# Reflectors multiplied up and the first layer norm moved into the root loops of an eigenvector merge, the last stage overlapped, and row buffers cleared by GpSimd

## What was changed

The first norm becomes passes of ScalarE, one in each of the first four levels; the few operations for the reciprocal root stay on VectorE, in level 3. The reflector blocks no longer wait for the eigenvectors: their product is built by TensorE with ScalarE's copies, in levels 1 to 4 behind the second and third turn of each level, and at the end of level 4 it is multiplied into `vt2`, so that the level's last turn gives the finished vectors. The last stage projects first and applies W1 after it, which leaves out its transposes; each group has its own norm, scaling and stores, while TensorE has the next group. GpSimd clears `rows`, and clears `vt` after the first four transposes of the LSTM's result.

In the last stage below, of TensorE, lines without a sign are kept or context; the lines that it drops are those of L694 to L753 above.

```diff
+def reflector_steps():
+    low = range(NT - 1, 0, -1)
+    steps = {lv: [] for lv in range(len(LEVELS))}
+    steps[1] = [("gram", p) for p in range(NT)] + [("start", p) for p in range(NT)]
+    for r in range(6):
+        steps[2 if r < 3 else 3] += [("square", p) for p in range(NT)] + [("grow", p) for p in range(NT)]
+    steps[3] += [("across", p) for p in range(NT)] + [("block", p) for p in range(NT)]
+    for pb in low:
+        steps[4] += [("front", pb)] + [("apply", pb, t) for t in range(pb, NT)]
+    steps[4] += [("front", 0)] + [("finish", t) for t in range(NT)]
+    steps[4] += [("flip", t) for t in range(NT)] + [("merge", t) for t in range(NT)]
+    return steps
...
+def copied_before(lv, n):
+    steps = REFLECTORS[lv]
+    if lv < 4:
+        return max([i + 1 for i in range(n) if steps[i][1] == steps[n][1]], default=0)
+    return max([i + 1 for i in range(n) if steps[i][0:1 + (steps[n][0] == "apply")] != steps[n][0:1 + (steps[n][0] == "apply")]], default=0)
...
-            pool.wait_ge(back_ps, B)
+            pool.wait_ge(back_ps, NT)
             pool.memset(vt, 0.0).then_inc(vt_clear, 1)
+            pool.wait_ge(state_ready, 2 * len(STEPS_L))
+            pool.memset(rows[:], 0.0).then_inc(rows_clear, 1)
+            for p in range(NT):
+                pool.wait_ge(refl_sb, R_BASE[1] + p + 1)
+                pool.tensor_tensor(lap[:, p, P:2 * P], lap[:, p, 0:P], ltm[:, 0, 0:P], ALU.mult).then_inc(refl_low, 1)
...
-            act.wait_ge(var_ready, 1)
+            def first_norm(lv):
+                tiles = [(b, t, stat[:, :, NT * b + t:NT * b + t + 1]) for b in range(B) for t in range(NT)]
+                if lv == 0:
+                    act.wait_ge(x1_in, 1)
+                    for n, (b, t, m) in enumerate(tiles):
+                        if n >= NT:
+                            act.wait_ge(x1_link, n - 3)
+                        act.activation(vrow[:, t * D:(t + 1) * D], xs[:, b, t, :], ACT.Copy, accum_out=m[:, 0, :]).then_inc(x1_link, 1)
+                if lv == 1:
+                    act.wait_ge(x1_link, 64)
+                    act.activation(stat[:, 1, :], stat[:, 0, :], ACT.Copy, scale=-1.0 / D).then_inc(x1_link, 1)
+                    act.wait_ge(x1_link, 65)
+                    for n, (b, t, m) in enumerate(tiles):
+                        if n >= NT:
+                            act.wait_ge(x1_link, 65 + n - 3)
+                        act.activation(vrow[:, t * D:(t + 1) * D], xs[:, b, t, :], ACT.Square, bias=m[:, 1, :], accum_out=m[:, 2, :]).then_inc(x1_link, 1)
+                if lv == 2:
+                    act.wait_ge(x1_link, 129)
+                    act.activation(stat[:, 2, :], stat[:, 2, :], ACT.Copy, scale=1.0 / D, bias=1e-5).then_inc(x1_link, 1)
+                    act.wait_ge(x1_link, 130)
+                    act.activation(stat[:, 0, :], stat[:, 2, :], ACT.Sqrt).then_inc(var_root, 1)
+                if lv == 3:
+                    act.wait_ge(var_ready, 1)
+                    for b, t, m in tiles:
+                        act.activation(xs[:, b, t, :], xs[:, b, t, :], ACT.Identity, bias=m[:, 1, :], scale=m[:, 3, :]).then_inc(x1_done, 1)
...
+            def reflectors(lv):
+                for n, step in enumerate(REFLECTORS[lv]):
+                    what, p = step[0], step[1]
+                    act.wait_ge(refl_ps, R_BASE[lv] + n + 1)
+                    b = bank[4 + p]
+                    if what == "gram":
+                        m = act.activation(lap[:, p, 0:P], b[:, 0:P], ACT.Copy, scale=taus[:, 1, p:p + 1])
+                    if what == "start":
+                        act.activation(lap[:, p, 0:P], b[:, 0:P], ACT.Copy)
+                        m = act.activation(lap[:, p, 2 * P:3 * P], b[:, 2 * P:3 * P], ACT.Copy)
+                    if what == "square":
+                        m = act.activation(lap[:, p, 0:2 * P], b[:, 0:2 * P], ACT.Copy)
...
+                    m.then_inc(refl_sb, 1)
...
@@ -405,6 +496,8 @@
                 act.activation(rows[:, 11, 1:1 + F], rows[:, 7, 1:1 + F], ACT.Sqrt).then_inc(dc_root, 1)
                 copy_vt(lv, n, "turn2", vt)
                 copy_vt(lv, n, "turn3", vt2)
+                reflectors(lv)
+                first_norm(lv)
                 act.wait_ge(dc_sqrt, lv * 2 + 2)
                 act.activation(cols[:, 31, :], cols[:, 30, :], ACT.Sqrt).then_inc(dc_root, 1)
...
-            act.wait_ge(u_ready, 1)
-
-            with act.Fori(0, GROUPS) as i:
+            for t in range(2):
+                act.wait_ge(un_ps, t + 1)
+                act.activation(vt2[:, t, :], bank[4 + t][:], ACT.Copy).then_inc(un_sb, 1)
+            def keep_q(g):
                 for j in range(NT):
-                    act.activation(ga[:, j, :], xs[:, bass.ds(4 * i + j, 1), :, :].rearrange("p b t d -> p (b t d)"), ACT.Copy).then_inc(m_in, 1)
+                    act.wait_ge(q_ps, 4 * g + j + 1)
+                    act.activation(ga[:, j, :], bank[j][:], ACT.Copy).then_inc(q_sb, 1)
+            keep_q(0)
+            for g in range(GROUPS):
                 for j in range(NT):
-                    act.wait_ge(m_xt, 4 * i + (j + 1))
-                    act.activation(gb[:, j, :], bank[j][:], ACT.Copy).then_inc(m_xts, 1)
-                for j in range(NT):
-                    act.wait_ge(m_h, 4 * i + (j + 1))
-                    act.activation(lap[:, j, :], bank[j][:], ACT.Relu, bias=b1col[:]).then_inc(m_hs, 1)
-                act.wait_ge(m_ys, 4 * i + 4)
-            act.wait_ge(var_ready, 2)
-            act.activation(stat[:, 1, :], stat[:, 0, :], ACT.Sqrt).then_inc(var_root, 1)
+                    act.wait_ge(m_h, 4 * g + j + 1)
+                    act.activation(lap[:, j, :], bank[4 + j][:], ACT.Relu, bias=b1col[:]).then_inc(m_hs, 1)
+                if g:
+                    act.wait_ge(var_ready, g + 1)
+                    act.activation(stat[:, 1, 16 * g - 16:16 * g], stat[:, 0, 16 * g - 16:16 * g], ACT.Sqrt).then_inc(var_root, 1)
+                if g + 1 < GROUPS:
+                    keep_q(g + 1)
+            act.wait_ge(var_ready, GROUPS + 1)
+            act.activation(stat[:, 1, 48:64], stat[:, 0, 48:64], ACT.Sqrt).then_inc(var_root, 1)
...
+            def cell_of(into, *pairs):
+                for i, (a, b) in enumerate(pairs):
+                    m = pe.matmul(into, a, b, start=(i == 0), stop=(i == len(pairs) - 1))
+                return m
+            def reflectors(lv):
+                if REFLECTORS[lv]:
+                    pe.wait_ge(vt_copied, 4 * lv + 3)
+                for n, step in enumerate(REFLECTORS[lv]):
+                    what, p = step[0], step[1]
+                    b, seg, rest = bank[4 + p], slice(p * P, (p + 1) * P), slice((p + 1) * P, N)
+                    y, yt, grown = lap[:, p, 0:P], lap[:, p, P:2 * P], lap[:, p, 2 * P:3 * P]
+                    pe.wait_ge(refl_sb, R_BASE[lv] + copied_before(lv, n))
+                    if what == "gram":
+                        m = cell_of(b[:, 0:P], *[(vcols[:, t, seg], vcols[:, t, seg]) for t in range(p, NT)])
+                    if what == "start":
+                        pe.wait_ge(refl_low, p + 1)
+                        cell_of(b[:, 0:P], (yt, ident[:]))
+                        m = cell_of(b[:, 2 * P:3 * P], (yt, ident[:]), (ident[:], ident[:]))
+                    if what == "square":
+                        cell_of(b[:, 0:P], (yt, y))
+                        m = cell_of(b[:, P:2 * P], (y, yt))
+                    if what == "grow":
+                        m = cell_of(b[:, 2 * P:3 * P], (yt, grown), (ident[:], grown))
+                    if what == "across":
+                        for t in range(p, NT):
+                            m = pe.transpose(b[:, t * P:(t + 1) * P], vcols[:, t, seg], ident[:])
+                    if what == "block":
+                        m = cell_of(b[:, p * P:], (grown, mrows[p][:, p * P:]))
+                    if what == "front":
+                        m = cell_of(bank[4][:, seg], (vcols[:, p, seg], ident[:]))
+                        if p < NT - 1:
+                            m = cell_of(bank[4][:, rest], *[(vcols[:, t, seg], vcols[:, t, rest]) for t in range(p + 1, NT)])
+                    if what == "apply":
+                        t = step[2]
+                        b, rows_t = bank[4 + t], mrows[p][:, t * P:(t + 1) * P]
+                        m = cell_of(b[:, seg], *([(ident[:], ident[:])] if t == p else []), (rows_t, junk[:, seg]))
+                        if p < NT - 1:
+                            m = cell_of(b[:, rest], *([(ident[:], vcols[:, t, rest])] if t > p else []), (rows_t, junk[:, rest]))
+                    if what == "finish":
+                        for t in range(NT):
+                            old = [] if (p == 0) != (t == 0) else [(ident[:], ident[:])] if p == 0 else [(vcols[:, t, seg], ident[:])]
+                            m = cell_of(b[:, t * P:(t + 1) * P], *old, (junk[:, seg], mrows[0][:, t * P:(t + 1) * P]))
```

(195 more changed lines are left out.)

94 lines of the change are left out of this document (5 added, 89 removed).

## The program it belongs to

```python
def _layernorm(x, axis=-1, eps=1e-05):
    m = jnp.mean(x, axis=axis, keepdims=True)
    v = jnp.var(x, axis=axis, keepdims=True)
    return (x - m) / jnp.sqrt(v + eps)

def _L0_gnn_ref(x, adj, Wg0, bg0, Wg1, bg1, Wih, Whh, bih, bhh):
    h = jax.nn.relu(jnp.einsum('ts,bsh->bth', adj, x @ Wg0 + bg0))
    h = jax.nn.relu(jnp.einsum('ts,bsh->bth', adj, h @ Wg1 + bg1))
    for p in range(1, 5):          # an LSTM over windows of p nodes; its last state replaces the window's last node
        ...
    return h

def _L1_gnn_ref(features, A, W1, b1, W2, b2):
    deg = jnp.sum(A, axis=0) + jnp.sum(A, axis=1) - jnp.diagonal(A)
    d_inv_sqrt = jnp.where(deg > 0, jax.lax.rsqrt(deg), 0.0)
    L_norm = d_inv_sqrt[:, None] * (jnp.diag(deg) - A) * d_inv_sqrt[None, :]
    _, U = jnp.linalg.eigh(L_norm)                     # 512 x 512
    h = jax.nn.relu(jnp.einsum('mn,bnd->bmd', U.T, features) @ W1 + b1)
    return jnp.einsum('nm,bmd->bnd', U, h @ W2 + b2)

# x: (16, 512, 128), adj: (512, 512), float32
x = _layernorm(x + _L0_gnn_ref(x, adj, ...))
x = _layernorm(x + _L1_gnn_ref(x, adj, ...))
```

## The kernel as it stood

| what | us |
|---|---|
| median of 3 runs (5474.37 to 5475.57) | 5474.39 |
| profiled execution, its time | 5473.27 |
| its span in the trace | 5471.5 |
| PE busy in the span | 3346.4 (61%) |
| DVE busy | 4280.1 (78%) |
| ACT busy | 974.1 (18%) |
| POOL busy | 353.1 (6%) |

### Its profile

One profiled execution on the slowest core, in us unless ns is written; L12 is line 12 of the kernel. 1 busy time (PEld: TensorE's weight loads), 2 busy tenths in 40 slices (PEclk: granted clock), 3 DMA queues, 4 the chain that ended last, 5 costly groups with the idle time before them and its releaser, 6 DMA issues.

```text
span 5471.5 us, 76319 instructions
## 1 busy us (share of the span) xinstructions
PE 3346.4 (61%) x18912; PEld 2350.3 (43%) x18912; DVE 4280.1 (78%) x27125; ACT 974.1 (18%) x4360; POOL 353.1 (6%) x1802
## 2 busy tenths in 40 slices
PE   6888888788877777777766556575122130330675
PEld 4566656666666666666632222222122130210343
DVE  7666666777778888888889999999888879799334
ACT  1111112222222222222211243333000000000010
POOL 1111111111111111000000000000000000000000
PEclk6555555555555555555577778787555555565688
DMA  2000000000000000000000000000000000000001
GB/s 62 1 1 1 1 1 1 1 1 1 1 1 1 1 1 1 1 1 1 1 1 1 1 1 1 1 1 1 1 0 0 0 0 0 0 0 0 0 0 31
DMA packets 20803, 17.42 MB, mean 3 GB/s; under 512 B 6544, under 2 KB 16784, under 8 KB 20368
## 3 DMA queue, kind: packets, MB, share of 16 engines
q1 hardware_dynamic: 20368, 12.65, 0.9%
HBM read 8.41 MB, written 4.20 MB: 2 GB/s over the span
## 4 chain that ended last, share of the span: by engine, by line
DVE 61%; PE 31%; issue 7%; ACT 1%; DMA 0%; DVEq 0%
PE bank L490 10%; PE bank L502 5%; PE bank L494 3%; PE bank L473 2%; DVE qp L1309 2%; DVE ycol L946 2%; DVE dif L1693 2%; PE bank L485 2%; DVE ts L978 2%; DVE tau_row L962 1%; DVE qp L1296 1%; DVE jcol L970 1%; DVE gated L960 1%; DVE lapw L981 1%; DVE pcol L958 1%
## 5 line engine op out<-in xcount | busy, mean ns | idle before, releaser
L490 PE MATMUL bank<-lapw,hid 128*32 128x160 f32 (+3 forms) x10200 | 659.9, 421 | 59.9 <-DVE lapw L919 16.2
L561 PE MATMUL bank<-hid,rows 128*128 128x512 f32 (+1 forms) x504 | 323.1, 809 | 272.0 <-ACT dif L361 268.9
L490 PEld LDWEIGHTS bank<-lapw,hid 128*32 128x32 f32 x10200 | 394.1, 162 | 185.0 <-DVE lapw L981 83.0
L502 PE MATMUL bank<-xp,ones 128*128 128x1 f32 x1020 | 299.2, 362 | 278.8 <-DVE xp L970 278.8
L500 PE MATMUL bank<-xp,ones 128*128 128x1 f32 x1020 | 299.2, 362 | 186.0 <-DVE xp L952 186.0
L502 PEld LDWEIGHTS bank<-xp,ones 128*128 128x128 f32 x1020 | 255.7, 312 | 322.3 <-DVE xp L970 322.3
L500 PEld LDWEIGHTS bank<-xp,ones 128*128 128x128 f32 x1020 | 255.7, 311 | 229.6 <-DVE xp L952 229.6
L561 PEld LDWEIGHTS bank<-hid,rows 128*128 128x128 f32 x504 | 121.6, 248 | 464.9 <-ACT dif L361 293.5
L473 PE MATMUL bank<-xn,ones 128*128 128x2 f32 x1020 | 299.2, 363 | 18.5 <-DVE xn L899 17.4
L324 ACT ACTIVATE swap<-vcols 128x4 f32<-128x4 f32 (+3 forms) x510 | 105.5, 207 | 1149.1 <-DVE xp L952 1149.1
L494 PEld LDWEIGHTS bank<-lapw,ident 128*128 128x128 f32 x956 | 240.2, 312 | 157.9 <-issue 157.9
(11 more groups left out here) (753 smaller groups left out, 8090.1 us busy)
## 6 DMA issues: line engine op xcount, KB each, us to landing
out_x<-xs SPq DMA_DIRECT2D x16, 256.0 KB, 3.3
lapw<-in_adj SPq DMA_DIRECT2D x1, 1024.0 KB, 5.6
bias_rows<-in_L_gnn_bg SPq DMA_DIRECT2D x8, 64.0 KB, 6.0
hid<-pair SPq DMA_DIRECT2D x32, 1.0 KB, 1.7
bias_rows<-in_L_gnn_b SPq DMA_DIRECT2D x4, 64.0 KB, 5.9
wg<-in_L_gnn_Wg SPq DMA_DIRECT2D x2, 64.0 KB, 5.0
wg<-in_L_gnn_W SPq DMA_DIRECT2D x2, 64.0 KB, 4.6
dif<-in_L_gnn_Wih SPq DMA_DIRECT2D x1, 0.5 KB, 7.4
```

Source lines behind the costliest of these rows:

```text
L490: m = pe.matmul(bank[1][32 * q:32 * q + 32, 0:(T + 1) * 32].rearrange("p (u i) -> p u i", i=32), acols[:, t, k:k + 1].to_broadcast([P, 32] ...
L502: pe.matmul(bank[2][:, 4 * NB:4 * NB + 1], ones[:, 0:P], xp[:, 1:2], start=True, stop=True).then_inc(vp_ps, 1)
L561: m = pe.matmul(bank[4 * h + q][:, 0:cols_], wih_t[:, p - 1, q * P:(q + 1) * P], hid[:, b0:b0 + nb, t:t + (nw - 1) * p + 1:p], start=True, ...
```

## On the chip

Faster: a run takes 4.6% less time than it did.

The changed kernel takes 5221.35 us (median of 4 runs, 5220.33 to 5222.68) against 5474.38 us before (median of 4 runs): a ratio of 0.9538, 95% interval 0.9522 to 0.9555, or 253 us less. The forecast was 5234 us with a range of 5212 to 5262.

A forecast was written before the change was run, and what follows sets the result against it. The prediction took one serial path as the bound, with VectorE busy 65.3 of 72 us in a root loop. 210 us from the end plus 35 us, less 4 us, gave 241 us gained: 5234 us, range 5212 to 5262.

The forecast's parts named there:

- The reflectors: Between merges and last stage, 5095 to 5237 us: multiplying them up moves under root loops, so nothing of it comes back.
- The first norm: Before the merges: norm and row clearing, 54 us, leave VectorE, which waits for leaf transfers until about 3874; saved 35 us.
- The new small operations: On VectorE: its new small operations cost 4 us, taken off the gain.
- The last stage: End of kernel: turn of U 4 us, four groups of 37 us, 14 us after the last product; 376 us become 166.
- The other side: Root loops and last stage: new work doesn't fit, TensorE at half clock; 250 us return, about 5490 us; slower 0.02.

## Review

### Why the prediction was right, and where it was off

The prediction said that three stretches leave the one serial path and that only the transfers of the leaf vectors limit the gain. The measured gain is 253 us, the forecast 241. The main cause is that the reflectors no longer stand between the merges and the last stage: 141.3 of the 253 us. The last stage gave 74.4, the start of the merges 39.9, and the merges took 2.7 back. Of the 12 us between forecast and measurement 4.9 lie at the start of the merges, 5.8 behind the merges and 1.3 in the small operations.

- **The reflectors. Right as a term, incomplete as a reason, and the main cause of the outcome.** The step said that the 142 us between the merges and the last stage become work under root loops, where TensorE and ScalarE had time, so that nothing comes back. Nothing measurable did: 141.3 us went. With the same steps put behind the root loops, where nothing hides them, the kernel took 5291.75 us instead of 5221.35. Only 70 us were therefore hidden; the other 71 had stopped existing. The old form of the squarings took one block after another, each squaring waiting for a copy, in 24 rounds of 3.2 us, 77 us in all; the new one takes four independent blocks abreast, a round of all four in 3.57 us. With the steps still exposed and their squarings put one block after another again, and no product changed, the kernel took 5341.99 us, 50.2 us more. That leaves about 21 us of the 71 that were not tested apart. The prediction missed this because it priced only the room for the work, never the work; its number did not suffer, as the new form fits under the loops with much room. Whether the old form would have fitted too is not shown.
- **The first norm. Right mechanism, one term mis-sized.** It said that the merges would wait for the leaf transfers and start near 3874 us, because the zeroing ahead of them comes 4 us earlier. They started at 3870.2. The zeroing came 8.1 us earlier (3844.7 instead of 3852.8 us), right behind the copy of the leaves: that term was half of what it should have been. 39.9 us came instead of 35; about 1.5 of them are leaves that ended sooner in that execution. With the norm back on VectorE the merges started 32.7 us later and the kernel took 5249.69 us, 28 us more and not the 48.7 that the norm takes there. With the zeroing late again the merges started 5.8 us later: the transfers are the bound.
- **The new small operations. Wrong.** It charged 4 us to VectorE for them. The six in level 3 cost under 0.1 us, for they lie in its wait for a product: the lead over the kernel before is 40.29 us in front of them and 40.22 behind them. The merges were still 2.7 us longer, so that the term looks nearly right, but that is luck. In level 3 a stretch with the same 28 matmuls had a granted clock of 0.50, 0.70 before, and 1.5 us of the lead went there; the rest went in steps of at most 0.6 us at later waits for TensorE. In four other executions with the same reflector steps the merges took 1184.8, 1185.5, 1186.2 and 1189.4 us, against 1188.1 in the changed kernel and 1185.4 before, so the 2.7 us lie within the spread between executions. In the last three of the four the small operations were as in the changed kernel.
- **The last stage. Right mechanism, a little too dear.** It said 37 us for a group, 4 for the turn of U and 14 behind the last product, 166 us. Measured: 35.8, 3.0 and 13.7, in all 160.2 us, where 376 had stood with the reflectors. Of the 1.8 us of waits booked for each group only 0.8 came, the wait for the last bias add. With TensorE made to wait for each group's norm the kernel took 5247.4 us, 26 us more. The 23.7 us at the end are those behind the last product. There the kernel before had the whole norm of its last group, 14.7 us, and the scaling of all groups, 13.05; now it has the rest of that norm, 5.9 us, since most of it runs under the last products, and the scaling of one group, 2.50. The transfers behind the scaling fell from 7.0 to 3.8 us.
- **The other side.** The prediction's way to a slower kernel was that the new work would not fit under the root loops and that TensorE would run the last stage at half its clock. Neither is near: the steps take 78 us under four loops of 518 us (72, 94, 135 and 217), ScalarE's longest set of 64 passes takes 24.7, and the granted clock of the last stage is 1.00. Two of the prediction's sums are slightly off: 5474.4 less 241 is 5233, not 5234, and 250 us on top of 5234 are 5484, not 5490.

On the clock, the trace shows 1.00 (2.4 GHz) over the groups of the last stage, where TensorE is busy for 139.9 of 143.6 us, and 0.50 (1.2 GHz) in the old squarings from 5101.9 to 5121.3 us, where it waits at every step and is busy for 12.1 of 19.4. The Trainium skill, "TensorE: Matmul & The Clock Gate", Part 1, says that "the default state is throttled, and activity releases the throttle"; these rows agree with it.

### What to carry to other kernels

Before pricing a move off the critical path, price the moved work in its new form and ask how much is the wait of one small step for another. Taking independent chains of small products abreast can be worth nearly as much as hiding them: here about 50 us of 141, against 70 for the hiding. When an engine is freed, look for the next thing that it must wait for, since that and not the freed time sets the gain: here 54 us of VectorE's time were freed, and 32 serial transfers left about 38 of them as gain. And before a small difference is explained, see how much the same stretch varies between executions.

### What the runs showed of the hardware

A pause of TensorE cost more than its length here. In the last stage, each of three waits of 6 us for the norm was followed by a projection of 16.63 to 16.67 us at a granted clock of 0.84, in place of 14.00 us at 1.00. In the squarings the same products, taken one block at a time with waits of 0.4 us between them, had a granted clock of 0.51 over 40 us though TensorE was busy for 30.7 of them; abreast, without waits, they had 0.79 over 14 us, busy for 13.65.

A ScalarE pass over 128 x 128 with an accumulated sum took 0.31 us and its read of the accumulator 0.20 us, yet 64 such pairs started within 18.4 us (3944.0 to 3962.4), 0.29 us apart: a read starts 0.20 us into its pass and ends 0.12 us into the next one, so that a pair costs 0.29 us and not 0.51.
